# The last round's layer norms of a graph attention kernel, moved between engines

### What does this kernel compute?

```python
z_l = x @ W_lang.T; z_g = x @ W_grav.T; v = x @ W_V.T
zn = z_l / max(norm(z_l), 1e-8)
A_l = max(zn @ zn.T, 0) * not_eye * adj          # then rows divided by their sum: K_l
A_g = exp(-d2(z_g) / (2 sigma^2)) * not_eye * adj # then rows divided by their sum: K_g
K = sigmoid(gate) * K_l + (1 - sigmoid(gate)) * K_g
r = x + (K @ v) @ W_O.T
m = mean(r); var = mean((r - m) ** 2)             # over the 512 features
y = (r - m) / sqrt(var + 1e-5)
```

### What does the change do?

In the last round the layer norm of the round in front takes the form that it has in the loop: mean on the vector engine, squares on ScalarE, factors on GpSimd. The layer norm of the last round is cut in halves. Graphs 0 and 1 take that form too, with half-sized small operations. Graphs 2 and 3 keep `bn_stats` and the Newton steps on the vector engine, which scales those two graphs only; ScalarE scales graphs 0 and 1. The inverse root on GpSimd and its semaphores' counts are otherwise unchanged; the halves' semaphores are `last_step` and `back_ready`.

```diff
@@ -62,6 +62,8 @@
 NT = len(PROJECT_ORDER)
 
 NORMALISE_AFTER = {3: (0,), 5: (1,), 6: (2,), 7: (3,)}
+LAST_SQUARES_AFTER = ((), (1, 2), (3,), ())
+FRONT, BACK = slice(0, GB // 2), slice(GB // 2, GB)
 SQUARES_AFTER = ((), (0,), (1, 2), (3,))
 GRAM_ORDER = [e for e, a in PROJECT_ORDER[:C]]
 assert (GB + NT + GB) % RING == 0 and GB == RING
...
@@ -307,10 +309,10 @@
             transfers(NG - 2, 0, y_before=y_pairs[NG // 2 - 2, 1], x_again=x_pairs[NG // 2 - 1, 0])
             transfers(LAST, 1, y_before=y_pairs[NG // 2 - 1, 0], x_again=x_pairs[NG // 2 - 1, 1])
             for b in range(GB):
-                if b == 0:
-                    sp.wait_ge(normed, GB * LAST + 1)
+                if b < GB // 2:
+                    sp.wait_ge(normed, GB * LAST + b + 1)
                 else:
-                    sp.wait_ge(normed_last, b)
+                    sp.wait_ge(normed_last, b - GB // 2 + 1)
                 sp.dma_start(y_pairs[NG // 2 - 1, 1, b], y_nodes[1][:, b]).then_inc(y_stored[b], 16)
             for b in range(GB):
                 sp.wait_ge(y_stored[b], 16 * NG)
...
@@ -634,18 +636,25 @@
                 copy_pl(g)
                 for b in range(GB):
                     if b == 1 and last:
+                        sum_squares(g - 1, 1 - parity, 0)
                         exp_g(g)
                     if b == 2 and not last:
                         exp_g(g)
                     if b == GB - 1 and last:
                         split_k(g, last=True)
                     split_v(g, b)
-                    if not first and not last:
-                        for graph in SQUARES_AFTER[b]:
+                    if not first:
+                        for graph in LAST_SQUARES_AFTER[b] if last else SQUARES_AFTER[b]:
                             sum_squares(g - 1, 1 - parity, graph)
                 if last:
-                    for b in range(GB):
-                        normalise(g - 1, 1 - parity, b)
+                    normalise(g - 1, 1 - parity, 0)
+                    normalise(g - 1, 1 - parity, 1)
+                    sum_squares(g, parity, 0)
+                    sum_squares(g, parity, 1)
+                    normalise(g - 1, 1 - parity, 2)
+                    normalise(g - 1, 1 - parity, 3)
+                    normalise(g, parity, 0)
+                    normalise(g, parity, 1)
                 else:
                     for t in range(NT):
                         split_t(g + 1, t)
@@ -662,7 +671,6 @@
                 iteration(i + 1, 1)
             iteration(NG - 2, 0)
             iteration(NG - 1, 1, last=True)
-            normalise(LAST, 1, 0)
 
 
         @block.vector
...
@@ -868,47 +876,47 @@
                                                in1=y_nodes[parity][:, b], op0=ALU.mult, op1=ALU.add,
                                                accum_out=ln_sum[:, b:b + 1]).then_inc(resid_made, 1)
 
-            def mean(g):
-
-                dve.wait_ge(resid_made, GB * (g + 1))
+            def mean(g, graphs=slice(0, GB)):
+                dve.wait_ge(resid_made, GB * g + graphs.stop)
                 if g is not FIRST:
                     dve.wait_ge(ln_ready, g)
-                nc.vector.tensor_scalar(ln_mean[:], ln_sum[:], -1.0 / D, None, ALU.mult).then_inc(mean_made, 1)
+                nc.vector.tensor_scalar(ln_mean[:, graphs], ln_sum[:, graphs], -1.0 / D, None, ALU.mult)\
+                    .then_inc(mean_made, 1)
 
             def bn(g, parity, b):
                 dve.wait_ge(resid_made, GB * g + b + 1)
                 nc.vector.bn_stats(stats[:, b], y_nodes[parity][:, b]).then_inc(stats_made, 1)
 
-            def layernorm_seed(g):
-                dve.wait_ge(var_made, g + 1)
-                nc.vector.tensor_scalar(ln_var_half[:], ln_var[:], -0.5, None, ALU.mult)
-                nc.vector.tensor_scalar(ln_root[:, 0].bitcast(I32), ln_var[:].bitcast(I32), -0.5, ROOT_MAGIC,
+            def layernorm_seed(step, graphs):
+                dve.wait_ge(var_made, step + 1)
+                nc.vector.tensor_scalar(ln_var_half[:, graphs], ln_var[:, graphs], -0.5, None, ALU.mult)
+                nc.vector.tensor_scalar(ln_root[:, 0, graphs].bitcast(I32), ln_var[:, graphs].bitcast(I32), -0.5, ROOT_MAGIC,
                                         ALU.mult, ALU.add).then_inc(ln_seed, 1)
 
-            def layernorm_start(g):
-                dve.wait_ge(squares_made, GB * (g + 1))
-                nc.vector.tensor_scalar(ln_var[:], ln_square[:], 1.0 / D, LN_EPS, ALU.mult, ALU.add).then_inc(var_made, 1)
-                layernorm_seed(g)
-
-            def layernorm_from_bn(g):
-
-                dve.wait_ge(stats_made, GB * (g - LAST + 2))
-
-
-                step = 5 * (g - LAST + 1)
...
+            def layernorm_start(g, graphs=slice(0, GB)):
+                dve.wait_ge(squares_made, GB * g + graphs.stop)
+                nc.vector.tensor_scalar(ln_var[:, graphs], ln_square[:, graphs], 1.0 / D, LN_EPS, ALU.mult, ALU.add)\
+                    .then_inc(var_made, 1)
+                layernorm_seed(g, graphs)
+
+            def layernorm_last():
+
+                dve.wait_ge(stats_made, GB // 2)
+                mean_a, mean_b = stats[:, BACK, 1], stats[:, BACK, 4]
+                nc.vector.tensor_tensor(ln_part[:, 0, BACK], mean_a, mean_b, ALU.add).then_inc(ln_part_made, 1)
+                nc.vector.tensor_tensor(ln_part[:, 1, BACK], mean_a, mean_b, ALU.subtract).then_inc(ln_part_made, 1)
+                nc.vector.tensor_tensor(ln_part[:, 2, BACK], stats[:, BACK, 2], stats[:, BACK, 5], ALU.add)\
                     .then_inc(ln_part_made, 1)
+                dve.wait_ge(ln_part_made, 3)
+                nc.vector.tensor_tensor(ln_part[:, 3, BACK], ln_part[:, 1, BACK], ln_part[:, 1, BACK], ALU.mult)\
                     .then_inc(ln_part_made, 1)
-                layernorm_seed(g)
+                nc.vector.tensor_scalar(ln_part[:, 4, BACK], ln_part[:, 2, BACK], 1.0 / D, LN_EPS, ALU.mult, ALU.add)\
+                    .then_inc(ln_part_made, 1)
+                nc.vector.tensor_scalar(ln_mean[:, BACK], ln_part[:, 0, BACK], -0.5, None, ALU.mult)
+                dve.wait_ge(ln_part_made, 5)
+                nc.vector.scalar_tensor_tensor(out=ln_var[:, BACK], in0=ln_part[:, 3, BACK], scalar=0.25,
+                                               in1=ln_part[:, 4, BACK], op0=ALU.mult, op1=ALU.add).then_inc(var_made, 1)
+                layernorm_seed(LAST + 1, BACK)
 
             def iteration(g, parity, first=False):
                 before = None if first else (g - 1, 1 - parity)
@@ -961,48 +969,49 @@
                 add_s(g)
                 residual(*before, 2)
                 residual(*before, 3)
-                bn(*before, 0)
+                mean(g - 1)
                 split_v(g, 0)
                 add_d(g)
-                bn(*before, 1)
                 edges_l_last(g)
                 edges_g(g)
                 coefficients(g)
                 scale_last(g)
-                bn(*before, 2)
+                split_v(g, 1)
                 sum_k_last(g)
-                split_v(g, 1)
+                layernorm_start(g - 1)
                 split_v(g, 2)
                 split_k(g, last=True)
                 split_v(g, 3)
-                bn(*before, 3)
-                layernorm_from_bn(g - 1)
-                for b in range(GB):
-                    residual(g, parity, b)
-                    if b:
-                        bn(g, parity, b - 1)
-                bn(g, parity, GB - 1)
-                dve.wait_ge(ln_ready, g)
-                layernorm_from_bn(g)
-
-                dve.wait_ge(ln_seed, g + 1)
+                residual(g, parity, 0)
+                residual(g, parity, 1)
+                mean(g, FRONT)
+                residual(g, parity, 2)
+                bn(g, parity, 2)
+                residual(g, parity, 3)
+                layernorm_start(g, FRONT)
+                bn(g, parity, 3)
+                layernorm_last()
+
+                dve.wait_ge(ln_seed, g + 2)
                 for n in range(NEWTON):
-                    at = NS * g + 3 * n
+                    at = 3 * n
                     if n:
-                        dve.wait_ge(ln_step, at)
-                    nc.vector.tensor_tensor(ln_root[:, 1], ln_root[:, 0], ln_root[:, 0], ALU.mult).then_inc(ln_step, 1)
-                    dve.wait_ge(ln_step, at + 1)
-                    nc.vector.tensor_tensor(ln_root[:, 2], ln_root[:, 1], ln_var_half[:], ALU.mult).then_inc(ln_step, 1)
-                    dve.wait_ge(ln_step, at + 2)
+                        dve.wait_ge(last_step, at)
+                    nc.vector.tensor_tensor(ln_root[:, 1, BACK], ln_root[:, 0, BACK], ln_root[:, 0, BACK], ALU.mult)\
+                        .then_inc(last_step, 1)
+                    dve.wait_ge(last_step, at + 1)
+                    nc.vector.tensor_tensor(ln_root[:, 2, BACK], ln_root[:, 1, BACK], ln_var_half[:, BACK], ALU.mult)\
+                        .then_inc(last_step, 1)
```

(58 more changed lines are left out.)

### What did one profiled run look like?

How to read it: one execution, slowest core, us unless ns; L and a number is a source line. 1 busy time by engine, 2 the same in 40 slices (tenths; PEclk the granted TensorE clock), 3 DMA queues, 4 the chain that set the end, 5 groups by cost and what they waited for, 6 DMA issues and landing times.

```text
span 1139.5 us, 19391 instructions
## 1 busy us (share of the span) xinstructions
PE 1121.5 (98%) x5817; PEld 960.5 (84%) x5817; DVE 787.5 (69%) x1643; ACT 557.2 (49%) x1010; POOL 508.2 (45%) x1016
## 2 busy tenths in 40 slices
PE   8999999999999999999999999999999999999994
PEld 7888888888888888888888888888888888888883
DVE  4567767666767666767666776666776766776767
ACT  4434454554454554454554454454455455445442
POOL 2035455435445444445544545544545543545522
PEclk9999999999999999999999999999999999999997
DMA  9123444334444334444424444423444424444222
GB/s 240 64 60 75 125 125 130 91 111 111 129 120 130 101 101 120 120 120 132 107 94 122 122 115 138 121 87 116 119 116 133 129 86 117 111 127 122 93 101 74
DMA packets 123376, 129.71 MB, mean 114 GB/s; under 512 B 14944, under 2 KB 80608, under 8 KB 123360
## 3 DMA queue, kind: packets, MB, share of 16 engines
q1 hardware_dynamic: 123360, 129.52, 41.1%
HBM read 95.75 MB, written 33.74 MB: 114 GB/s over the span
## 4 chain that ended last, share of the span: by engine, by line
PE 96%; DVE 1%; DMA 1%; issue 1%; POOL 0%; SPq 0%; ACT 0%; DVEq 0%; POOLq 0%
PE ring L324 46%; PE ring L345 10%; PE ring L343 10%; PE ring L344 10%; PE gram_ps L358 5%; PE gram_ps L357 5%; PE gram_ps L356 5%; PE turn_ps L388 2%; DMA wg_raw<-in_L_gnn_W_grav 1%; PE gram_ps L324 1%; PE turn_ps L324 0%; DVE t_lo L672 0%; DVE stats L880 0%; PE ring L435 0%; SPq L239 0%
## 5 line engine op out<-in xcount | busy, mean ns | idle before, releaser
L672 DVE TENSOR_TENSOR t_lo<-ring,t_hi 128x512 fp32r<-128x512 f32 x256 | 173.3, 689 | 182.4 <-ACT t_hi L539 182.4
L1049 POOL TENSOR_TENSOR xt_lo<-xt_whole,xt_hi 128x512 fp32r<-128x512 f32 x128 | 170.1, 1359 | 235.4 <-ACT xt_hi L539 235.4
L324 PE MATMUL ring<-xt_hi,u_hi 128*128 128x512 f32 x640 | 249.0, 389 | 0.0
L324 PE MATMUL ring<-xt_lo,u_hi 128*128 128x512 f32 x640 | 249.0, 389 | 0.0
L324 PE MATMUL ring<-xt_hi,u_lo 128*128 128x512 f32 x640 | 249.0, 389 | 0.0
L539 ACT ACTIVATE t_hi<-ring 128x512 fp32r<-128x512 f32 x256 | 153.2, 599 | 187.9 <-PE ring L324 181.0
L343 PE MATMUL ring<-wvo_hi,xt_hi 128*128 128x512 f32 x512 | 205.8, 402 | 0.0
L345 PE MATMUL ring<-wvo_hi,xt_lo 128*128 128x512 f32 x512 | 200.3, 391 | 0.0
L344 PE MATMUL ring<-wvo_lo,xt_hi 128*128 128x512 f32 x512 | 199.7, 390 | 0.0
L539 ACT ACTIVATE v_hi<-ring 128x512 fp32r<-128x512 f32 x128 | 75.9, 593 | 252.2 <-PE ring L345 252.2
L358 PE MATMUL gram_ps<-t_hi,xt_lo 128*128 128x256 f32 x512 | 144.9, 283 | 0.0
(11 more groups left out here) (147 smaller groups left out, 1817.3 us busy)
## 6 DMA issues: line engine op xcount, KB each, us to landing
x_blocks<-in_x SPq DMA_DIRECT2D x128, 256.0 KB, 4.5
y_nodes<-in_x SPq DMA_DIRECT2D x16, 1024.0 KB, 7.3
wo_raw<-in_x SPq DMA_DIRECT2D x16, 1024.0 KB, 7.4
out_y<-y_nodes SPq DMA_DIRECT2D x64, 256.0 KB, 2.0
out_y<-wo_raw SPq DMA_DIRECT2D x64, 256.0 KB, 2.0
wl_raw<-coef_dram SPq DMA_DIRECT2D x31, 512.0 KB, 3.6
wg_raw<-scale_dram SPq DMA_DIRECT2D x31, 256.0 KB, 3.5
wl_raw<-in_L_gnn_W_lang SPq DMA_DIRECT2D x4, 256.0 KB, 4.0
```

Of the source, the lines that this page charges most:

```text
L324: last = nc.tensor.matmul(out, lhsT, rhs, start=(n == 0), stop=(n == len(pairs) - 1))
L672: return nc.vector.tensor_tensor(out, whole, hi.bitcast(F32), ALU.subtract)
L1049: nc.gpsimd.tensor_tensor(xt_lo[parity][:, :, b], xt_whole[:, :, b], xt_hi[parity][:, :, b].bitcast(F32), ALU.subtract).then_inc(xt_lo_mad ...
```

### How fast was the old version?

| | before |
|---|---|
| median of 3 runs | 1138.89 us (1138.09 to 1140.15) |
| the profiled execution's own time | 1141.29 us |
| its span in the profile | 1139.5 us |
| TensorE matmul busy | 1121.5 us (98%) |
| vector engine busy | 787.5 us (69%) |
| ScalarE busy | 557.2 us (49%) |
| GpSimd busy | 508.2 us (45%) |
| last matmul ends | about 1126.0 us |
| last aggregates on TensorE, four of them | 1123.05 to 1126.03 us |
| last four stores, issued | 1134.87 to 1136.67 us |
| ScalarE, four scalings of 128x512 in a row | 2.93 us |
| vector engine, two `bn_stats` of 128x512 in a row | 1.28 us |

### What did the forecast say?

TensorE was taken to bound the kernel nearly throughout, the vector engine the tail after the last matmul. An earlier residual and fewer bn_stats, less mean, start and wait, gave 1.7 to 2.1 us: 1136.9 us, range 1135.5 to 1139.0.

### Faster or slower?

New time over old: 0.9978, so close to no change.

Over 22 runs each the kernel after took 1137.14 us in the median (1135.91 to 1141.62) and the kernel before 1139.95 us (1137.59 to 1142.54). The ratio is 0.9978, with a 95% interval of 0.997 to 0.9986: 2.5 us faster, between 1.6 and 3.4 us. The profiled span is 1135.7 us beside 1139.5.

The account below looks back on a forecast made before the run.

Parts of the forecast that it names:

- The residual could start 1.75 us earlier: Vector engine, last round: with the layer norm of the round in front moved away, first residual at about 1124.2, not 1125.95.
- The halves add little: Last round's layer norm: two bn_stats go (1.2 us), against a mean (0.1 us), its start (0.4 us) and a ScalarE wait.
- GpSimd and the vector engine finish their halves side by side: Closing chains: GpSimd ends at 1131.9; the vector engine reaches its first scaling at 1132.0 after 3.07 us.
- A gain of 1.7 to 2.1 us: Final stores: first issued at 1132.8 instead of 1134.87, last at about 1134.5 rather than 1136.2.
- The way to the slower side: Mid-round: ScalarE's squares or GpSimd's product delay coefficients and last transposition by over 2 us; about 1141.5 us, slower 0.05.

### Why was the prediction right, and where it was sized low?

**The main cause.** In the kernel before, the vector engine finished the last split of a value matrix and then did one `bn_stats` and nine small operations for the round in front, while the first product of the last round lay ready in PSUM. The trace before, TensorE's last matmul of that product and then the vector engine:

```profile
1123.59 0.39 PE L324 MATMUL ring<-v_hi,kt_lo 128*128 128x512 f32 x1
```

```profile
1124.26 0.68 DVE L880 BATCH_NORM_STATS2 stats<-y_nodes 128x6 f32<-128x512 f32 x1
1124.98 0.17 DVE L899 TENSOR_TENSOR ln_part<-stats 128x4 f32<-128x4 f32 x1
...
1125.88 0.16 DVE L885 TENSOR_SCALAR ln_root<-ln_var 128x4 int32<-128x4 int32 x1
```

The product is there at 1123.98, and the first residual, which reads it, starts at 1125.95. Everything from there to the factors of the last scalings ran on the vector engine in one chain. The change takes this work out from there. Measured from a mark in the last round ahead of all changed instructions (the start of the transposition of `p_l` on TensorE), the first residual starts 1.84 us earlier, and the first of the last stores 2.27 us. With the new form for the round in front alone, the last round's own layer norm left as it was, the store came 1.84 us earlier, with the residual earlier by as much. With only the order changed, all `bn_stats` kept on the vector engine, but the last one and the nine small operations moved ahead of the last split, where the engine has idle time, it still came 1.43 us earlier. So most of the gain is one of place; 0.4 us come from less work on the engine, and another 0.4 us from the halves.

**The residual could start 1.75 us earlier:** right, 1.84 us. From the start of the last split to the first residual 1.69 us went, and the split itself starts 0.15 us earlier, as a `bn_stats` that had stood ahead of the edges is gone.

**The halves add little:** right, and a little too small. Two `bn_stats` fewer were worth 1.2 us, against which stood a mean, a start and a wait for ScalarE's squares. The prediction cut the path from first residual to first store from 8.92 to 8.6 us; it became 8.49, a gain of 0.43 us. The wait was sized at 0.4 us and was 0.15: the vector engine's residuals ended at 1126.03 and its next operation started at 1126.18. But that won little, as the squares came almost when foreseen, 3.55 us after the first residual and not 3.6, and the vector engine reached them later, after 3.43 us and not 3.2, with two pauses of some 0.1 us on the way. Two misses cancelled there, and the 0.1 us that is left is spread over small steps.

What sets the time of the squares shows in the trace after. The mean that they read is made at 1124.10, but ScalarE starts them at 1124.65, behind two scalings of the round in front, and those waited for GpSimd's factors until 1123.19. So the closing chain now comes through GpSimd and ScalarE; squares ahead of the scalings were not tried. With the halves alone, the layer norm of the round in front left at its old place, these factors came late: the vector engine stood still for 2.52 us until they were there, and the first store came 2.71 us later than before.

**GpSimd and the vector engine finish their halves side by side:** right. GpSimd's last operation ended at 1130.21 and the vector engine began to scale at 1130.38. From its first operation on `bn_stats` results to its first scaling the vector engine's chain took 3.13 us for two graphs, 3.07 us for four (the prediction used the latter). GpSimd took 3.51 us for two and 3.54 us for four. Half the width saves nothing in either chain. What the halves gain stands ahead of the chain: from the first residual to its first operation the vector engine took 5.02 us before and 4.65 us after, as ScalarE squares two of the graphs. The Trainium skill (VectorE: DVE Perf Modes, "The TRN2 errata") has fp32 `tensor_tensor` take (N+151)/0.96 ns, an estimate of 0.161 us for four columns and 0.69 us for 512: the traces agree, with 0.16 to 0.17 and 0.69 us.

**"A gain of 1.7 to 2.1 us":** this is the step that was too low. The first store was thought to move by 2.1 us and moved by 2.27; of that, the residual that starts 1.84 and not 1.75 us earlier and the tail that is 8.49 and not 8.6 us long make up 0.1 us each. The last store was thought to be issued 1.7 us earlier, at 1134.5 and not 1136.2; it was issued 2.05 us earlier (25.12 us after the mark, before 27.17). And the end of the span moved by 2.29 us, with the first store and not with the last. From the first store's issue to the end it takes 4.63 us before and 4.61 us after, and 4.57 to 4.65 us in the three traces of the experiments, though the four issues are spread over 1.80 us in three of the five kernels and 2.02 us in the other two. From the last store's issue it takes 3.28 us before and 3.04 us after. The DMA view shows why, of the kernel before and then of the kernel after, each from 1130 to 1145 us in 40 slices of 0.375 us:

```profile
GB/s 0 0 0 126 388 361 371 361 371 382 382 55 0 0 0 295 371 393 371 377 393 371 224 0 0 0 0 0 0 0 0 0 0 0 0 0 0 0 0 0
```

```profile
GB/s 0 0 0 0 0 317 366 377 377 382 388 377 213 0 0 0 0 0 0 0 0 0 0 0 0 0 0 0 0 0 0 0 0 0 0 0 0 0 0 0
```

The last block before runs at about 380 GB/s from the sixteenth to the twenty-third slice, the only block after from the sixth to the thirteenth: eight slices both times, for the same 1.05 MB, without a gap. So the end follows the first of the stores, and the gain is that store's, 2.27 us. The Trainium skill (DMA: Bandwidth & Descriptors, "Anatomy of one DMA") fits a transfer that GpSimd issues by about 2.0 us fixed plus the bytes at 436 GB/s. By it an estimate for these 1.05 MB, taken as one transfer, is 4.4 us. Here, with four stores issued by the sync engine, the traces have 4.6 us, of which 1.05 MB at the measured 380 GB/s are 2.8 us: the rate is lower than the page's, and the rest of 1.8 us is near its fixed part.

**The way to the slower side,** that ScalarE's squares or GpSimd's product delay the coefficients and the last transposition, didn't come: that transposition started 11.73 us after the mark, and 11.88 us before. ScalarE's four squares of the round in front fell between its splits.

**The time.** 1136.9 us was forecast from a before of 1138.89, a gain of 2.0 us; the median is 1137.14 us beside 1139.95 over 22 runs. That 1136.9 lies so near is partly luck: the kernel before came out 1.1 us above the median of three runs that was started from, and the gain was larger too, so that the two misses cancelled. The ratio's interval of 0.997 to 0.9986 lies on both sides of the bound of 0.2%, as the chances had it (faster by more than 0.2% 0.38, within 0.2% 0.57), with its middle just beyond it.

### What carries over to other kernels?

Where a chain on one engine sets the end, look at what its program order puts between the last input that others wait for and the first operation of the closing chain; work of an earlier round there costs its full length (1.69 us here), and moved ahead, to where that engine has idle time, it cost 0.27 us, though it stayed on the same engine. Split the closing chain over two engines only after the results that it must wait for are early: the same halves lost 2.7 us behind late factors and won 0.4 us behind early ones. To judge a change of 2 us in a launch of 1.1 ms, compare traces from a mark just ahead of the change, since the set-up alone differed by 1.6 us between the two profiled executions before and after, and one of the partial changes showed no gain in its median of 11 launches, but 1.84 us in its trace.

### What did the runs show of the hardware that was not expected?

The set-up, up to the first gram of the first round, took 50.8 us in the profiled execution before and 49.2 us after, with nothing changed in it; in the three experiments' traces it took 50.7 to 52.1 us. Part of this is TensorE's clock. In every trace TensorE waits for the vector engine some 13 to 16 us into the span. Before, that idle time is 2.21 us, and from about 15.3 to 18.7 us the granted clock is 0.50, the lower level of 1.2 GHz; the three experiments show the same dip behind idle times of 1.88 to 2.93 us. After, the idle time is 1.40 us, and the clock stays at 1.00. The view by stretches, from 16 to 17 us, of the kernel before and then after; the third number from the end is the granted clock, and the x in the first bracket the matmuls:

```profile
16.00:17.00 1.00, 1.00 (x4) 0.78 (x3) 0.00 (x0) 0.00 (x0) 0.00 (x0) 0.50 1.02 236
```

```profile
16.00:17.00 1.00, 1.00 (x6) 0.82 (x5) 0.30 (x1) 0.00 (x0) 0.00 (x0) 1.00 1.02 360
```

From the first matmul behind this idle time to the first gram it takes 35.5 to 35.7 us in the four traces with the dip and 34.8 us in the one without. So the dip goes with 0.7 to 0.9 us, and the other 0.7 us between before and after had arisen ahead of it (that matmul starts at 15.12 and at 14.39 us).

The rounds between took 1055.1 to 1055.7 us over the five traces, the set-up 49.2 to 52.1 us. So most of the difference between traces that no edit explains arises in the set-up; that the spread of single launches (1137.59 to 1142.54 us before) has the same source is likely, but not shown, as those launches have no trace. Small operations on GpSimd follow each other every 0.28 us at two columns as at four.
